# Layer of banded mixing and eight experts: x copied into out ahead of the end, down weights in one transfer

## What was changed

- The results of pass 0 go to `out` in two steps: SyncE copies x into `out`, DRAM to DRAM, in eight pieces during pass 0; the closing of a tile makes only silu(acc) * s, and GpSimd's queue sends it with an accumulating transfer (`accum_op=add`). The loads of x and the sums on VectorE and GpSimd go for these eight tiles. Four tiles of s are loaded at the end of pass 0 in place of two pairs; loads 4 to 7 wait for sends 0 to 3.
- The down weights of a chunk come in one transfer (4 MB of float32 in DRAM, 32 KB a partition) with one semaphore, in place of four of 1 MB with four.
- At the start the first load of wiT is issued first and the others wait for a tile of x each; the products with wiT are ordered for three tiles instead of four at first, with six banks of PSUM; the tables of the Gaussians are made after the last transpose; woT is loaded later.
- At the end ScalarE's copies in the last unit are added to g_sb by GpSimd before VectorE adds the last product; finals 8 and 9 are closed during the last unit; the last three stores go in halves; one set of down weight sums is made earlier.

```diff
-        for r in (T3, B11, B22, B21):
-            g.dma_start(m.wd(r), m.wd_h[n % NQ, r]).then_inc(m.s_wd[r], 16)
+        g.dma_start(m.wd_raw, m.wd_h[n % NQ]).then_inc(m.s_wd, 16)
...
-    for iq in range(4):
-        g.dma_start(m.wiT[:, iq, :, :], m.wi_h[iq]).then_inc(m.s_wi[iq], 16)
+    for iq in range(1, 4):
+        g.wait_ge(m.s_x[iq - 1], 16)
+        g.dma_start(m.wiT[:, iq, :, :], m.wi_h[iq]).then_inc(m.s_wi[iq], 16)
+    g.wait_ge(m.s_xn, NT - 1)
...
+    def send(f):
+        ps, t, _, _, who, _ = FINALS[f]
+        r0 = 1024 * ps + 128 * t
+        if f == 0:
+            g.wait_ge(m.s_pre, 16 * 8)
+        if who == "G":
+            g.wait_ge(m.s_fg, N_FG[f])
+        else:
+            g.wait_ge(m.s_fv, N_FV[f])
+        g.dma_start(m.out_h[r0:r0 + 128, :], m.g_sb[:, t, :], accum_op=ALU.add).then_inc(m.s_out[f % 4], 16)
...
+    for t in range(8):
+        s.wait_ge(m.s_pr, 14 * (20 + 4 * t))
+        s.dma_start(m.out_h[128 * t:128 * (t + 1), :],
+                    m.x_h[HALO + 128 * t:HALO + 128 * (t + 1), :]).then_inc(m.s_pre, 16)
...
+    for f in range(16):
+        r0 = 1024 * FINALS[f][0] + 128 * FINALS[f][1]
+        if 4 <= f < F1:
+            s.wait_ge(m.s_out[f - 4], 16)
+        elif f == F1:
+            for b in range(4):
+                s.wait_ge(m.s_out[b], 32)
...
+        s.dma_start(m.sf(f), m.s_h[r0:r0 + 128, :]).then_inc(m.s_fl[m.place(f)], 16)
+        if f >= F1:
+            s.dma_start(m.xf(f), m.x_h[HALO + r0:HALO + r0 + 128, :]).then_inc(m.s_fl[m.place(f)], 16)
...
-        if item == ("T", 8):
-            tables()
...
+            if i == NT - 1:
+                table(0)
+                table(1)
...
+                if k < LAST:
+                    t = m.tmp[:, 2 * i + x, :]
+                    v.wait_ge(m.s_sn, 6 * k + 2 * i + x + 1)
+                else:
+                    th, dh = C_BLOCKS[i]
+                    t = m.g_sb[:, 4 * th + 2 * unit[3] + x, 512 * dh:512 * (dh + 1)]
+                    v.wait_ge(m.s_pl, N_PL[k] + 2 * i + x + 1)
```

More of the change, by code:

```diff
@@ L46 @@
             ("a", S1, T1, False), ("c", A22, T4, False), ("a", S4, B22, False)]
+C_BLOCKS = ((0, 0), (1, 1), (1, 0))
 GPC = 4
@@ L76 @@
 _k = AT["D", 0, NQ - 1, 1]
-for _f, (_after, _who) in enumerate([(_k, "V"), (_k, "V"), (_k + 1, "V"), (_k + 1, "G"),
-                                     (_k + 2, "G"), (_k + 3, "G"), (_k + 4, "V"), (_k + 4, "G")]):
-    FINALS.append((0, 2 * (_f // 4) + _f % 2 + 4 * (_f % 4 // 2), AT["D", 0, NQ - 1, _f // 4], _after, _who))
+for _f, (_after, _who, _send) in enumerate([(_k, "V", _k + 1), (_k, "V", _k + 1), (_k + 1, "V", _k + 2),
+                                            (_k + 1, "G", _k + 1), (_k + 2, "G", _k + 2), (_k + 3, "G", _k + 3),
+                                            (_k + 4, "G", _k + 4), (_k + 4, "V", _k + 4)]):
+    FINALS.append((0, 2 * (_f // 4) + _f % 2 + 4 * (_f % 4 // 2), AT["D", 0, NQ - 1, _f // 4], _after, _who, _send))
 _k = AT["D", NP - 1, NQ - 1, 1]
 for _f, _who in enumerate(["VG", "VG", "VG", "VG", "VG", "VP", "VP", "VP"]):
-    FINALS.append((1, 2 * (_f // 4) + _f % 2 + 4 * (_f % 4 // 2), AT["D", 1, NQ - 1, _f // 4], _k, _who))
+    FINALS.append((1, 2 * (_f // 4) + _f % 2 + 4 * (_f % 4 // 2), AT["D", 1, NQ - 1, _f // 4], _k, _who, None))
 F1 = 8
-STORED = [0, 1, 2, 3, 4, 5, 6, 7, 8, 9, 10, 13, 11, 14, 12, 15]
 N_FV = [2 * sum("V" in t[4] for t in FINALS[:_f + 1]) for _f in range(16)]
 N_FG = [2 * sum("G" in t[4] for t in FINALS[:_f + 1]) for _f in range(16)]
-V_ORDER = [("T", 0), ("T", 1), ("V", 0, 0, 0), ("T", 2), ("V", 1, 0, 0), ("T", 3), ("V", 2, 0, 0), ("V", 3, 0, 0)]
-V_ORDER += [("V", _i, 0, 1) for _i in range(4)] + [("T", 4)] + [("V", _i, 1, None) for _i in range(4)]
-V_ORDER += [("T", 5)]
+FB = [0, 1, 0, 1, 0, 1, 2, 3, 4, 5, 0, 1, 2, 3, 4, 5]
+V_ORDER = [("T", 0), ("T", 1), ("V", 0, 0, 0), ("T", 2), ("V", 1, 0, 0), ("V", 2, 0, 0)]
+V_ORDER += [("V", _i, 0, 1) for _i in range(3)] + [("V", _i, 1, 0) for _i in range(3)]
+V_ORDER += [("T", 3), ("V", 3, 0, None)] + [("V", _i, 1, 1) for _i in range(3)]
+V_ORDER += [("T", 4), ("V", 3, 1, None), ("T", 5)]
 for _i in range(4, NT):
@@ L98 @@
     V_ORDER.append(("V", _i, 1, None))
+V_BANK, V_FREE = {}, {}
+_last = [_t[1:3] for _t in V_ORDER if _t[0] == "V" and _t[3] != 0]
+for _t in V_ORDER:
+    if _t[0] == "V" and _t[1:3] not in V_BANK:
+        _n = len(V_BANK)
+        V_FREE[_t[1:3]] = _last.index(list(V_BANK)[_n - 6]) + 1 if _n >= 6 else 0
+        V_BANK[_t[1:3]] = _n % 6
 class Mem:
@@ L126, in pool_program @@
     g = nc.gpsimd
+    g.dma_start(m.wiT[:, 0, :, :], m.wi_h[0]).then_inc(m.s_wi[0], 16)
     g.memset(m.ident[:, :], 0.0).then_inc(m.s_const, 1)
@@ L158, in pool_program, with final_product @@
     load_gu(3)
-    def final_sums(f):
-        ps, t, _, _, who = FINALS[f]
-        g.wait_ge(m.s_fl[m.place(f)], 32 * m.uses(f))
+    def final_product(f):
+        t = FINALS[f][1]
+        g.wait_ge(m.s_fl[m.place(f)], m.landed(f))
         for dh in range(2):
@@ L166, in final_sums, with final_sum @@
             y = m.g_sb[:, t, cols]
[L167 to L172, removed]
+            g.wait_ge(m.s_fs, 2 * f + dh + 1)
+            g.tensor_tensor(y, y, m.sf(f)[:, cols], op=ALU.mult).then_inc(m.s_fg, 1)
+    def send(f):
[8 more added lines that the diff above has]
+        g.dma_start(m.out_h[r0:r0 + 128, :], m.g_sb[:, t, :], accum_op=ALU.add).then_inc(m.s_out[f % 4], 16)
+    def final_sum(f):
+        t = FINALS[f][1]
+        g.wait_ge(m.s_fl[m.place(f)], m.landed(f))
+        for dh in range(2):
+            cols = slice(512 * dh, 512 * (dh + 1))
+            y = m.g_sb[:, t, cols]
+            g.wait_ge(m.s_fv, N_FV[f] - 1 + dh)
             g.tensor_tensor(y, y, m.xf(f)[:, cols], op=ALU.add).then_inc(m.s_fg, 1)
     for k, unit in enumerate(UNITS):
-        if k == LAST:
-            final_sums(F1)
         if unit[0] == "U":
@@ L194, in pool_program @@
             if first and unit[1]:
-                for b in range(2):
-                    g.wait_ge(m.s_out[b], 16 * (2 * unit[3] + 2))
-            for i, (th, dh) in enumerate(((0, 0), (1, 1), (1, 0))):
+                for b in range(4):
+                    g.wait_ge(m.s_out[b], 16 * (unit[3] + 1))
+            for i, (th, dh) in enumerate(C_BLOCKS):
                 for x in range(2):
                     y = m.g_sb[:, 4 * th + 2 * unit[3] + x, 512 * dh:512 * (dh + 1)]
-                    g.wait_ge(m.s_c, 6 * k + 2 * i + x + 1)
+                    if k == LAST:
+                        g.wait_ge(m.s_sn, 6 * k + 2 * i + x + 1)
+                    else:
+                        g.wait_ge(m.s_c, 6 * k + 2 * i + x + 1)
                     if first:
@@ L209, in pool_program @@
                 load_wd(chunk(unit) + 1)
-        for f in finals_after(k, "G"):
-            if f != F1:
-                final_sums(f)
+        for f, t in enumerate(FINALS):
+            if t[3] == k and t[4] == "G":
+                final_product(f)
+            elif t[3] == k and t[4] == "VG":
+                final_sum(f)
+            if t[5] == k:
+                send(f)
 def sync_program(nc, m):
@@ L223, in sync_program @@
         s.dma_start(m.s_h[128 * t:128 * (t + 1), :], m.s_st(t)).then_inc(m.s_sst[t % 4], 16)
[L225 to L237, removed]
@@ L239, in sync_program @@
     for b in range(4):
         s.wait_ge(m.s_sst[b], 16 * (NM // 4))
+    for t in range(8):
+        s.wait_ge(m.s_pr, 14 * (20 + 4 * t))
+        s.dma_start(m.out_h[128 * t:128 * (t + 1), :],
+                    m.x_h[HALO + 128 * t:HALO + 128 * (t + 1), :]).then_inc(m.s_pre, 16)
     s.wait_ge(m.s_pr, 14 * (AT["U", 0, NQ - 1, GPC - 1] + 1))
[L242 to L253, removed]
+    for f in range(16):
[3 more added lines that the diff above has]
+        elif f == F1:
+            for b in range(4):
+                s.wait_ge(m.s_out[b], 32)
+        elif f >= F1 + 2:
+            s.wait_ge(m.s_pr, 14 * (AT["U", NP - 1, NQ - 1, min(f - F1 - 2, GPC - 1)] + 1))
+        s.dma_start(m.sf(f), m.s_h[r0:r0 + 128, :]).then_inc(m.s_fl[m.place(f)], 16)
+        if f >= F1:
+            s.dma_start(m.xf(f), m.x_h[HALO + r0:HALO + r0 + 128, :]).then_inc(m.s_fl[m.place(f)], 16)
@@ new lines, in store @@
+    def store(f, halves):
+        ps, t, _, _, who, _ = FINALS[f]
+        r0 = 1024 * ps + 128 * t
+        for i in range(halves):
+            cols = slice(D // halves * i, D // halves * (i + 1))
+            if "G" in who:
+                s.wait_ge(m.s_fg, N_FG[f] - (halves - 1 - i))
+            else:
+                s.wait_ge(m.s_fv, N_FV[f] - (halves - 1 - i))
+            s.dma_start(m.out_h[r0:r0 + 128, cols], m.g_sb[:, t, cols]).then_inc(m.s_out[4], 16)
+    for f, halves in ((8, 1), (9, 1), (10, 1), (11, 1), (13, 1), (12, 2), (14, 2), (15, 2)):
+        store(f, halves)
@@ L256, in act_program, with table @@
+    for b in range(4):
+        s.wait_ge(m.s_out[b], 32)
+    s.wait_ge(m.s_out[4], 16 * 11)
 def act_program(nc, m):
     a = nc.scalar
```

(125 more changed lines are left out.)

13 lines of the change are left out of this document (3 added, 10 removed).

## The program it belongs to

```python
x = L0_attn_values                         # (2, 8192, 1024)
xn = _layernorm(x, axis=-1)
v = xn @ input_weights.T                   # 8 heads of 128
attended = einsum('hqk,bhkd->bhqd', probs, v)   # probs: a Gaussian of k - q, std 1, 2, 4 or 8
s = attended @ output_weight.T
acc = 0
for wg, wu, wd in experts:                 # 8 experts, wg and wu 1024x4096, wd 4096x1024
    acc = acc + (silu(xn @ wg) * (xn @ wu)) @ wd
x = x + s * silu(acc)
```

## Where the time went without the edit

| | us |
|---|---|
| median of the timed runs | 4924.95 |
| the profiled execution | 4951.25 |
| span of its slowest core (core 2) | 4950.2 |
| spans of cores 0 to 3, granted clock 0.980 to 0.987 | 4927.6 to 4950.2 |
| spans of cores 4 to 7, granted clock 0.994 to 0.996 | 4891.5 to 4896.5 |
| TensorE busy | 4860.0 (98%) |
| VectorE busy | 3317.3 (67%) |
| GpSimd busy | 2222.1 (45%) |
| ScalarE busy | 2105.2 (43%) |

### One profiled run, no edit

The page is one execution under the profiler, slowest core; times in us unless marked ns, Lnnn a source line. Parts: engine busy times, 40 slices in busy tenths (PEclk is TensorE's granted clock), DMA queues, the critical chain, the costliest instruction groups (busy, mean ns, idle before and its releaser), DMA issues.

```text
span 4950.2 us, 82185 instructions; the slowest of 8 cores (4891.5 to 4950.2 us)
## 1 busy us (share of the span) xinstructions
PE 4860.0 (98%) x22218; PEld 2196.9 (44%) x22416; DVE 3317.3 (67%) x5272; ACT 2105.2 (43%) x3480; POOL 2222.1 (45%) x2088
## 2 busy tenths in 40 slices
PE   7999999999999999999989999999999999999998
PEld 4444444444444444444433444444444444444443
DVE  3367667766766766776666667667667766766765
ACT  4344444444444444444433344444444444444443
POOL 0144444444444445444443444454444444445444
PEclk8899999999999999999988999999999999999998
DMA  5555555654655555455465445545444544554553
GB/s 132 124 80 92 90 86 81 94 89 78 99 86 81 90 90 88 80 94 89 78 145 123 79 77 99 90 78 94 88 86 84 94 86 78 99 89 79 92 90 107
DMA packets 86686, 455.14 MB, mean 92 GB/s; under 512 B 9584, under 2 KB 9584, under 8 KB 53360
## 3 DMA queue, kind: packets, MB, share of 16 engines
q0 software_dynamic: 74448, 406.88, 49.6%
q1 hardware_dynamic: 11808, 43.00, 2.5%
HBM read 839.91 MB, written 16.78 MB: 173 GB/s over the span
## 4 chain that ended last, share of the span: by engine, by line
PE 95%; DVE 2%; issue 1%; DMA 1%; POOL 0%; ACT 0%; SPq 0%; DVEq 0%; POOLq 0%; ACTq 0%
PE psum L622 92%; PE psum L538 1%; PE psum L570 1%; DMA xnT<-x 1%; DMA gu_sb<-x 0%; DVE tmp L462 0%; PE psum L556 0%; POOL h_sb L188 0%; PE psum L523 0%; DVE wd_sb L423 0%; DVE gu_sb L407 0%; DVE gu_sb L409 0%; DVE gu_sb L410 0%; DVE h_sb L483 0%; PE psum L541 0%
## 5 line engine op out<-in xcount | busy, mean ns | idle before, releaser
L462 DVE TENSOR_TENSOR tmp<-tmp,psum 128x512 f32<-128x512 f32 x2304 | 1525.2, 685 | 1029.6 <-PE psum L622 1018.6
L341 ACT ACTIVATE tmp<-psum 128x512 f32<-128x512 f32 x2304 | 1374.6, 597 | 1621.4 <-PE psum L622 1612.8
L622 PE MATMUL psum<-xnT,gu_sb 128*128 128x512 f16 x8192 | 1908.4, 381 | 1.4 <-ACT h_sb L308 1.4
L188 POOL TENSOR_TENSOR h_sb<-tmp 128x512 bf16<-128x512 f32 x768 | 969.4, 1272 | 1846.6 <-ACT tmp L350 1048.7
L622 PE MATMUL psum<-wd_sb,h_sb 128*128 128x512 bf16 x6976 | 1554.2, 382 | 14.7 <-DVE h_sb L480 2.6
L622 PE MATMUL psum<-x_sums,gu_sb 128*128 128x512 f16 x6144 | 1467.1, 382 | 30.4 <-DVE tmp L462 21.3
L622 PEld LDWEIGHTS psum<-xnT,gu_sb 128*128 128x128 bf16 x8192 | 805.1, 98 | 980.1 <-issue 50.1
L206 POOL TENSOR_TENSOR g_sb<-g_sb,tmp 128x512 f32<-128x512 f32 x744 | 919.3, 1267 | 606.7 <-DVE tmp L462 606.7
L622 PEld LDWEIGHTS psum<-wd_sb,h_sb 128*128 128x128 bf16 x7168 | 705.3, 98 | 863.9 <-issue 60.4
L622 PEld LDWEIGHTS psum<-x_sums,gu_sb 128*128 128x128 bf16 x6144 | 599.7, 98 | 781.7 <-issue 101.8
L350 ACT ACTIVATE tmp<-tmp 128x512 f32<-128x512 f32 x768 | 483.9, 630 | 967.5 <-DVE tmp L462 967.5
(11 more groups left out here) (71 smaller groups left out, 1050.8 us busy)
## 6 DMA issues: line engine op xcount, KB each, us to landing
gu_sb<-wgu POOLq DMA_DIRECT2D x256, 1024.0 KB, 10.3
wd_sb<-wd POOLq DMA_DIRECT2D x256, 512.0 KB, 11.9
gu_sb<-x SPq DMA_DIRECT2D x22, 512.0 KB, 5.3
s_spill<-h_sb SPq DMA_DIRECT2D x16, 512.0 KB, 2.6
out<-g_sb SPq DMA_DIRECT2D x16, 512.0 KB, 3.7
xnT<-s_spill SPq DMA_DIRECT2D x12, 512.0 KB, 7.9
xnT<-x SPq DMA_DIRECT2D x12, 512.0 KB, 8.8
wd_sb<-wiT POOLq DMA_DIRECT2D x4, 512.0 KB, 18.5
```

Of the source, the lines that this page charges most:

```text
L188: g.tensor_tensor(m.H(blk, n), m.tmp[:, tg, :], m.tmp[:, tu, :], op=ALU.mult).then_inc(m.s_pl, 1)
L341: a.activation(m.tmp[:, 2 * i + x, :], bank(k, x), AF.Copy).then_inc(m.s_sn, 1)
L462: v.tensor_tensor(t, t, bank(k, x), op=ALU.add).then_inc(m.s_c, 1)
L622: inst = p.matmul(out, lhs, rhs, start=(start and kt == 0), stop=(kt == 3), skip_group_check=True)
```

## On the chip

Run time went down by 1.0%.

The changed kernel takes 4890.16 us (median; its compared runs are 4862.97, 4863.68 and 4890.16), the kernel before 4924.95 us. The ratio is 0.9897, with a 95% interval of 0.9857 to 0.9938, which makes 4874 us out of 4925. Run again, each kernel beside the other, the ratio was 0.9932 (0.9912 to 0.9951): 4862.59 and 4864.16 us against 4896.06 to 4897.9 us. (In about half of all executions, of either kernel, one die or both are slowed by up to a fifth; comparisons leave these out, so they say nothing of how often a core is held down for long.) The intervals of the two ratios overlap. The two pairs agree on the time after, but not on the time before: 4919 to 4926 in the first, 4896 to 4898 in the second. The work of the change is worth some 34 us; the rest of the first pair's difference has to be looked for in the clock.

What follows compares the result with a forecast made beforehand. The prediction took the kernel as bound by TensorE over most of its length, with nothing to gain there. Gains of 8 + 3 + 15 + 3 = 29 us, less some 2, gave 4925 - 27 = 4898 us, 8 in 10 between 4880 and 4916.

Steps and rivals of the forecast that it cites:

- Start: First 30 us: holding back three wiT loads and fewer tiles first win 6 to 10 us; moving the tables about 3.
- Turn: 2560 to 2650 us: four early s loads, no x load or sum; 12 to 18 of 24 us idle back, net.
- sends that land late: First down units of pass 1: they wait for accumulating sends, which takes some 2 us off the gain.
- Down weights in one transfer: Steady part: the single transfer of 4 MB lies off the path, so about 0.
- End: Last 21 us: sums straight into g_sb, two tiles done early and half stores give 3 to 4 us of 19.

## Looking back

### Why the time came out as it did

The main cause of the measured gain is that four tiles of s, and not two pairs of s and x, are on chip before the 4 MB of down weights block the transfer engines at the turn (the closing of pass 0's eight tiles between the first units of pass 1). GpSimd's stand for a load falls from 23.5 to 15.5 us, and the turn takes 201.6 us in place of 217.8. With room for only two tiles of s, all else as changed, the kernel lost 16.7 of its 34 us; with the whole old closing put back it took 4881 to 4882 us and lost 18. What dropping x from the closing is worth by itself is not shown: the kernel with two places also has loads that wait for sends behind the weights. VectorE's wait of 10.5 us for x is gone in the changed kernel, and x frees the room: the half of the x tile's space that is free at the turn holds four tiles of 128x1024 float32, which is two pairs or four tiles of s.

The prediction, 4898 us (4880 to 4916), was a sum of 27 us taken off 4925. By steps:

- Start, 11 us, of which 8 by holding three loads of wiT back and by the new order, and 3 by moving the tables of the Gaussians. The sum is right: the first stage swapped in either kernel moved the time by 11 us, and the traces differ by 10.6. The split is not borne out by the traces. By 60 us TensorE has stood 20.8 us before and 18.5 after, some 2 us less, and the loads of x issued in the first 40 us took a median of 10.5 us to land, where they had taken 5.5: they did not get faster. Some 7 us more come between there and the end of the products with wiT (103.8 us before, 94.4 after). Before, ScalarE made the tables from 53.8 to 61 us, with two loads of its activation table of 1.28 us each, TensorE stood 4.59 us for it and went on at the lower clock (its next eight matmuls took 3.22 us, against 1.89 for eight at full clock); after, its longest wait past 60 us is 0.94 us. So the two errors of the split cancelled. No run separated the two parts.
- Turn, 15 us less 2 for sends that land late: 16.2 us by the trace, 18 by the run with the whole old closing. The mechanism held: the forecast that GpSimd would stand some 15 us for tile 4, a unit later, because its load waits for a send that is queued behind the weights, is the 15.5 us in the trace. The term was 3 to 5 us too small. The 2 us for late sends did not show: at the turn the loads of s wait for sends, and TensorE, VectorE, ScalarE and GpSimd themselves do not. The Trainium skill, page "DMA: Bandwidth & Descriptors", section "SWDGE vs HWDGE vs iDMA", says that an accumulating transfer can only be issued by GpSimd. The trace agrees in that the sends leave on GpSimd's queue; with weights ahead of them there, their median is 13.7 us to landing, against 2.9 us for SyncE's plain stores (core 4 after).
- Down weights in one transfer, "about 0": some 4 us. With four transfers in the changed kernel it took 4867 to 4868 us in place of 4863 to 4864, and 2.3 us of this lie in the steady parts. GpSimd issues for 0.57 us in place of 2.16 per chunk, and TensorE's small waits in the steady parts are 3.0 us in place of 5.1. That the shorter issue is what shortens them was not isolated.
- End, 3 us "of 19" (the row of the last 21 us, with 3.61 busy, leaves 17.4 idle): 3.5 by the trace; not run alone.

Together 34 us were measured where 27 were forecast. The sum was low by the turn and the single transfer.

The step that failed, and which put the forecast too high, was the base. The prediction subtracted work from 4925 as if that were all work, and had no term for the clock, although the profiled rows it rested on showed granted clocks of 0.74 and 0.81. At full clock the kernel before takes 4896 to 4901 us (18 runs on two chips), some 27 us less, and in the first profile its four cores at full clock end at 4891.5 to 4896.5 us. A stretch at 0.81 of some 160 us costs 30 us (160 x 0.19). In that profile cores 0 and 1 had one from 34 to 264 us, but for a few us, cores 2 and 3 had one at the start, one at the turn and a shorter one near the end, and these cores end at 4927.6 to 4950.2 us. In the runs beside the first result the kernel before took 4919 to 4926, the changed kernel 4863, 4864 and 4890; two of these lie below the forecast range, and the third lies in it because one die was held down for 161 us. So of the ratio 0.9897, 0.9932 is the change, and the remaining third of a per cent is, by this account, clock that the kernel before was denied more often in those few runs. That the timed runs of the kernel before had such a stretch is inferred from their time and from the one profile, as they have no record by core. Had the same 27 us been taken off the 4897 us of full clock, the forecast would have been 4870, 7 us from the 4863 that was measured there.

That the change itself spares the clock was my first theory, since it shortens the halts after which some of the stretches begin. The runs speak against it: with the old first stage in the changed kernel the time was what the work alone gives (4874, not 4900), the new first stage alone in the kernel before gave 11 us and not 36, the kernel before ran 18 of 18 compared times without a stretch, and with the new first stage two of six runs (down weights in four transfers) still had one. A halt is not needed either: in the kernel before a stretch began at 4853 us on core 2, and with the new first stage alone one began at 4694 us on core 0, each after at least 70 us at full clock in which TensorE was busy all but 0.2 us. What decides whether cores are held down stays open, and so does whether the change alters the odds.

The Trainium skill, "TensorE: Matmul & The Clock Gate", Part 1, "Seeing it yourself", tells of a limiter that takes a whole die to 13/16 (81.2%) once a third core starts dense matmuls, and holds it while the load lasts. The level agrees, 0.81 here. The rest does not: the stretches told of here end after some 160 to 360 us with the load unchanged (others are longer: with the changed kernel measured again, cores 0 and 1 of the profiled execution were held from 1433 us to the end), cores 6 and 7 were held down while 4 and 5 of the same die were not, and most compared runs on all eight cores show none; the measurement decides.

### What to carry to other kernels

When a profile is of the slowest core and its mean clock is below that of the others, split its time into work and clock before subtracting anything: compare landmarks on the cores at full clock, and forecast from their time. Where small loads compete with a large one, count how many are issued before it: here the room that x left for two more early loads of s was needed for the whole gain of the turn. A transfer that moves to another queue takes on what stands in that queue ahead of it, and so does everything that waits for its landing. When two changes go into one stage, look at what the busy engine waited for before and after; a right sum can hide a wrong split.

### What was not expected of the hardware

- A lowered clock of 0.81, and then full clock again under the same load. It lasted some 160 us on cores 4 to 7 after (26 us of time) and 230 us on cores 0 and 1 before. It began at a restart of TensorE in some cases, and with TensorE busy throughout in others (4853 us, core 2 before). It can take a whole die (cores 4 to 7, after) or a pair of cores (6 and 7, with the down weights in four transfers).
- One transfer of 4 MB in place of four of 1 MB gained about 4 us of 4868 although no engine waited for the weights in the steady part.
